# Turning the quantised rows by one transposing DMA per row tile, and loading the first tokens from GpSimd's queue

## Chip, cores and metric

The kernel runs on the 8 NeuronCores of one Trainium2 chip, each core with the same program on its own 1024 rows of the sequence. The metric is the device time of the slowest core in microseconds, as a median of several executions. The time before is 1776.6 us.

## What is computed

One layer on 8192 tokens of width 2048: a gated linear recurrence with an output projection, a layer norm, a feed-forward part with ternary weights (width 8192), and a layer norm again.

```python
i, f, g = x @ Wi.T, x @ Wf.T, x @ Wg.T
a = sigmoid(f)
b = silu(i) * (1 - a)
h = linear_scan(a, b)                    # h[t] = a[t]*h[t-1] + b[t]
xg = h * silu(g)
y = xg * rsqrt(mean(xg**2) + 1e-5) * w_norm
x = layernorm(x + y @ Wo.T)
...
xn = (x - mean(x)) / sqrt(var(x) + 1e-8)
s = 127 / max(abs(xn), axis=-1)
xq = clip(round(s * xn), -128, 127) / s
p = silu(xq @ sign(Wg).T) * (xq @ sign(Wu).T)
out = layernorm(x + p @ sign(Wd).T)
```

## The kernel before

Everything is written by hand, a program for each engine, with semaphores between them. Each engine runs its program strictly in order.

Projection (0 to about 407 us). Each core takes its 1024 tokens and 128 before them as 16 tiles of 128 input channels (`XS`, float32, from the input `xt`), which VectorE casts to bf16 (`XB`). The loop over `e` takes 16 blocks of 128 output channels. For block 0, TensorE goes through the input tiles in the outer loop as they come, with float32 weights `W0` that ScalarE casts to `WT[0]` in four quarters. From block 1 on, the weights come through four staging slots `STG` of 128x1024 float32 that SP loads in the fixed order of a table (`L_F`, `L_G`, `L_I`, `L_WO`), each slot when it has been emptied. VectorE casts the `f` and `i` weights, ScalarE the `g` and `wo` weights. The tanh `TH` of block `e` (ScalarE) frees the PSUM banks into which TensorE computes `f` of block `e+1`.

Row stage (420 to 546 us). The loop over `t` takes 8 tiles of 128 rows. TensorE makes the output projection in four 128x512 pieces per tile (`o_mm`, five PSUM banks in turn), VectorE adds the residual (`add_rows`) and takes statistics, ScalarE normalises (`X2`), VectorE finds the row maximum, scales, rounds with the magic constant and writes the integers `Q` (one buffer, float16, 128x2048). The integers must lie with channels on the partitions for the next matmuls: that is `XQ`, in 16 blocks of 128x128 per tile. In the kernel before TensorE turns them with the identity `IDB` (`transposes`), into PSUM banks 6 and 7, and ScalarE copies those to `XQ` (`rows_out`). In the same function TensorE multiplies ones by a diagonal `DG` of the row scales, which ScalarE keeps as `RB`. `transposes(t - 2)` stands after the first quarter of tile `t`. `rows_out(t - 1)` stands on ScalarE behind the normalising of tile `t` and, for tiles 3 to 6, behind two sign activations of ternary weights.

Feed-forward (526 us to the end). The first eight `UNITS` are gate and up products on 512 tokens each; units 0 to 3 read the tiles 0 to 3 of `XQ`, units 4 to 7 the tiles 4 to 7, and before unit 4 stands a wait for the last tile. Then 62 rounds of seven products each (a scheme that saves one of eight), and after each eight of them the down projection. SP's queue loads the weights through the same four slots.

Of the kernel before, what the change touches and what calls it, by code (L numbers as in the profile page):

```python
# [126 lines left out]
def build_nc():  # L127
# [3 lines left out]
    xn = nc.dram_tensor("xn", [T, D], F32, kind="ExternalInput").ap()  # L131
    wf = nc.dram_tensor("wf", [NC_, 128, D], F32, kind="ExternalInput").ap()
# [7 lines left out]
    idb_in = nc.dram_tensor("idb", [128, 128], F16, kind="ExternalInput").ap()  # L140
# [4 lines left out]
    with ctx:  # L145
# [10 lines left out]
        pe_r, pe_o, pe_t, pe_rb = (sem(n) for n in ("pe_r", "pe_o", "pe_t", "pe_rb"))  # L156
# [29 lines left out]
        IDB = at("IDB", [128, 128], F16, 0)  # L186
# [39 lines left out]
        W0 = [at(f"W0{j}", [128, D], F32, r2 + 73728 + 8192 * j) for j in range(3)]  # L226
# [48 lines left out]
        def sync_program(sync):  # L275
            sync.dma_start(out=IDB[:], in_=idb_in[:, :]).then_inc(cin, 16)
            sync.dma_start(out=IDF[:], in_=idf_in[:, :]).then_inc(cin, 16)
            sync.dma_start(out=WN[:], in_=wn_in[:, :]).then_inc(cin, 16)
            for q in range(4):
                for j, src in enumerate((wf, wi, wg)):  # L280
                    sync.dma_start(out=W0[j][:, 512 * q:512 * q + 512],
                                   in_=src[0, :, 512 * q:512 * q + 512]
                                   ).then_inc(w_first[q], 16)
                for c in range(4 * q, 4 * q + 4):
                    sync.dma_start(out=XS[:, c * TW:(c + 1) * TW],  # L285
                                   in_=xt[c]).then_inc(x_in[c], 16)
# [76 lines left out]

        def tensor_program(tensor):
# [100 lines left out]
            for n, (kind, j, half) in enumerate(UNITS):  # L465
                i = -2 if kind == "g" else -1
                if n == 1:
                    transposes(NT - 2)
# [635 lines left out]
```

## Time and profile before

| | before |
|---|---|
| median of 3 runs | 1776.6 us (1776.56 to 1777.38) |
| profiled execution, its own time | 1776.13 us |
| its span on the slowest core (core 5) | 1774.6 us |
| spans of the 8 cores | 1766.5 to 1774.6 us |
| TensorE busy | 1718.8 us, 97% |
| VectorE busy | 1018.1 us, 57% |
| ScalarE busy | 751.0 us, 42% |
| GpSimd busy | 0.2 us |

The profile is one execution on the slowest core. Busy time of TensorE counts matmuls as they lie in its pipeline, so it is read together with its gaps. The chain that ended last is followed back from the last instruction.

### The profile page before, as it was taken

The numbers are of one execution on the slowest core, as the hardware profiler recorded it, in microseconds if no ns is written. First come the engines' busy times: TensorE is split into PE (matmuls) and PEld (weight loads), VectorE is DVE, ScalarE is ACT, GpSimd is POOL, SyncE is SP. The second block draws the span as 40 slices with busy tenths as digits, with TensorE's granted clock in tenths as the row PEclk, the third lists the DMA queues.
The fourth block names the chain that finished last, engine by engine and source line by source line (L and its number), as shares of the span: only waits on it lengthen the run. The fifth ranks groups of instructions, "written<-read, shape, count | busy, mean of one in ns | idle before, by whom it ended". The sixth has DMA issues, their size and how long they took to land.

```text
span 1774.6 us, 24541 instructions; the slowest of 8 cores (1766.5 to 1774.6 us)
## 1 busy us (share of the span) xinstructions
PE 1718.8 (97%) x8368; PEld 794.6 (45%) x8368; DVE 1018.1 (57%) x1275; ACT 751.0 (42%) x905; POOL 0.2 (0%) x4
## 2 busy tenths in 40 slices
PE   3899999999999999999999999999999999999997
PEld 1344444444444444444444444444444444444443
DVE  1343344435887754665575566566557556755677
ACT  1333333332346632660562275066237507614733
POOL 0000000000000000000000000000000000000000
PEclk9899999999999999999999999999999999999999
DMA  8665555551345842770584287067338607824723
GB/s 225 209 223 187 183 186 187 186 174 60 99 151 158 279 133 60 237 244 30 177 262 131 72 247 252 1 215 244 110 95 255 220 1 236 261 74 137 241 88 152
DMA packets 81049, 296.36 MB, mean 167 GB/s; under 512 B 9248, under 2 KB 9376, under 8 KB 80032
## 3 DMA queue, kind: packets, MB, share of 16 engines
q1 hardware_dynamic: 80928, 294.79, 52.9%
q8 instruction: 70, 1.15, 0.3%
q14 instruction: 51, 0.42, 0.1%
HBM read 286.37 MB, written 8.39 MB: 166 GB/s over the span
## 4 chain that ended last, share of the span: by engine, by line
PE 82%; DMA 6%; DVE 4%; issue 3%; ACT 2%; SPq 2%; DVEq 0%; ACTq 0%
PE PS L500 32%; PE PS L547 22%; PE PS L413 6%; PE PS L370 6%; PE PS L368 6%; PE PS L376 3%; PE PS L374 3%; DMA STG<-fu 3%; DMA STG<-fg 2%; ACT A L913 2%; PE PS L366 2%; PE PS L484 1%; DMA XS<-xt 1%; DVE X L839 1%; SPq L285 1%
## 5 line engine op out<-in xcount | busy, mean ns | idle before, releaser
L547 PE MATMUL PS<-WD,P 128*128 128x512 fp8e4 x2048 | 443.9, 379 | 1.3 <-issue 0.2
L547 PEld LDWEIGHTS PS<-WD,P 128*128 128x128 bf16 x2048 | 199.6, 98 | 245.7 <-issue 6.9
L839 DVE SCALAR_TENSOR_TENSOR X<-PS,RS,X 128x512 f32<-128x512 f32 x256 | 191.7, 749 | 193.7 <-PE PS L547 193.2
L913 ACT ACTIVATE A<-STG 128x1024 fp8e4<-128x1024 f32 x256 | 265.5, 1049 | 59.9 <-DMA STG<-fu 31.7
L500 PE MATMUL PS<-XQ,A 128*128 128x512 f16 x992 | 234.3, 379 | 6.4 <-DVE P L813 6.4
L500 PE MATMUL PS<-XQ,S 128*128 128x512 f16 x992 | 234.3, 379 | 0.3 <-DVE XQ L772 0.3
L500 PE MATMUL PS<-BT,A 128*128 128x512 f16 x992 | 234.2, 379 | 0.0
L980 ACT COPY PS<-PS 128x512 f32<-128x512 f32 x62 | 35.6, 575 | 404.1 <-PE PS L500 404.1
L370 PE MATMUL PS<-XB,WT 128*128 128x512 bf16 x512 | 198.8, 388 | 0.0
L368 PE MATMUL PS<-XB,WT 128*128 128x512 bf16 x512 | 198.7, 388 | 0.0
L500 PEld LDWEIGHTS PS<-XQ,A 128*128 128x128 fp8e4 x992 | 96.2, 98 | 125.9 <-issue 11.7
L500 PEld LDWEIGHTS PS<-XQ,S 128*128 128x128 fp8e4 x992 | 97.0, 98 | 117.6 <-issue 0.8
L500 PEld LDWEIGHTS PS<-BT,A 128*128 128x128 fp8e4 x992 | 97.1, 98 | 117.0 <-issue 0.4
L366 PE MATMUL PS<-XB,WT 128*128 128x128 bf16 x512 | 113.8, 222 | 34.9 <-DVE XB L586 32.2
L913 ACT ACTIVATE WD<-STG 128x1024 fp8e4<-128x1024 f32 x128 | 134.6, 1055 | 21.7 <-DMA STG<-fd 21.6
L500 PE MATMUL PS<-BT,S 128*128 128x512 f16 x496 | 117.2, 379 | 0.2 <-ACT PS L973 0.2
L958 ACT ACTIVATE GT<-TG 128x512 f16<-128x512 f32 x124 | 75.8, 622 | 86.9 <-DVE TG L792 73.5
L413 PE MATMUL PS<-WO,Y 128*128 128x512 bf16 x512 | 111.8, 379 | 0.0
L374 PE MATMUL PS<-XB,WT 128*128 128x512 bf16 x256 | 98.8, 386 | 0.0
L376 PE MATMUL PS<-XB,WT 128*128 128x512 bf16 x256 | 98.7, 385 | 0.0
L366 PEld LDWEIGHTS PS<-XB,WT 128*128 128x128 bf16 x512 | 51.0, 100 | 99.4 <-issue 41.8
L738 DVE TENSOR_TENSOR A<-A,A 128x1024 fp8e4<-128x1024 fp8e4 x62 | 75.6, 1219 | 12.5 <-ACT A L913 12.3
(91 smaller groups left out, 1380.7 us busy)
## 6 DMA issues: line engine op xcount, KB each, us to landing
STG<-fg SPq DMA_DIRECT2D x128, 512.0 KB, 5.6
STG<-fu SPq DMA_DIRECT2D x128, 512.0 KB, 5.8
STG<-fd SPq DMA_DIRECT2D x128, 512.0 KB, 5.7
STG<-wo SPq DMA_DIRECT2D x32, 512.0 KB, 7.8
STG<-wf SPq DMA_DIRECT2D x30, 512.0 KB, 6.5
STG<-wg SPq DMA_DIRECT2D x30, 512.0 KB, 8.2
STG<-wi SPq DMA_DIRECT2D x30, 512.0 KB, 5.9
XS<-xt SPq DMA_DIRECT2D x16, 576.0 KB, 20.1
```

The source lines that it names most:

```text
L366: tensor.matmul(ps[:, 0:WIN], lhsT, xb(c, 0, WIN), start=(c == 0), stop=(c == NC_ - 1))
L368: tensor.matmul(ps[:, WIN:WIN + 512], lhsT, xb(c, WIN, 512), start=(c == 0), stop=(c == NC_ - 1))
L370: return tensor.matmul(ps[:, WIN + 512:TW], lhsT, xb(c, WIN + 512, 512), start=(c == 0), stop=(c == NC_ - 1))
L374: tensor.matmul(PG[:, 0:512], lhsT, xb(c, WIN, 512), start=(c == 0), stop=(c == NC_ - 1))
L376: return tensor.matmul(PG[:, 512:1024], lhsT, xb(c, WIN + 512, 512), start=(c == 0), stop=(c == NC_ - 1))
L413: return tensor.matmul(bank(n % 5), y_tiles[:, t, c, :], WO[:, c * D + 512 * o:c * D + 512 * o + 512], start=(c == 0), stop=(c == NC_ - 1))
L500: mm = tensor.matmul(bank(into), tile(weights, c), moving[:, :, c, :], start=(first and c == 0), stop=(c == 7), skip_group_check=True)
L547: return tensor.matmul(bank(5 + m % 3), P[:, k * T + 128 * t:k * T + 128 * t + 128], WD[:, k * D + 512 * o:k * D + 512 * o + 512], start=( ...
L738: vector.tensor_add(S1[i % 2][:], a[2][:], a[3][:], saturate=False).then_inc(v_s1, 1)
L839: vector.scalar_tensor_tensor(x2_part(t, o), bank(5 + m % 3), RS[:, t:t + 1], x2_part(t, o), ALU.mult, ALU.add).then_inc(v_acc, 1)
L913: scalar.activation(dst, STG[load % SLOTS][:], AF.Sign, saturate=False).then_inc(s_free, 1)
L958: scalar.activation(dst[:], src[:], AF.Silu).then_inc(s_silu, 1)
```

## The change

It has two parts. In the row stage the 16 transposes per tile leave TensorE, and ScalarE's two copies per tile too; in the place of the copies ScalarE issues one transposing DMA from `Q` to `XQ`, and all that waited for the transposes (`pe_t`) or the copies waits for this DMA (`s_xq`, now 16 per tile). At the start the weights of block 0 are laid out by the host as four contiguous pieces (`w0`), which SP issues first. The 16 tiles of x go out on GpSimd's queue. The loads of block 1 on SP wait for x tiles 11 and 15, and VectorE casts the first `f` weights ahead of its wait for the tanh.

```diff
         def sync_program(sync):
-            sync.dma_start(out=IDB[:], in_=idb_in[:, :]).then_inc(cin, 16)
+
+            for q in range(4):
+                sync.dma_start(out=W0[q][:], in_=w0[q]).then_inc(w_first[q], 16)
             sync.dma_start(out=IDF[:], in_=idf_in[:, :]).then_inc(cin, 16)
             sync.dma_start(out=WN[:], in_=wn_in[:, :]).then_inc(cin, 16)
-            for q in range(4):
-                for j, src in enumerate((wf, wi, wg)):
-                    sync.dma_start(out=W0[j][:, 512 * q:512 * q + 512],
-                                   in_=src[0, :, 512 * q:512 * q + 512]
-                                   ).then_inc(w_first[q], 16)
-                for c in range(4 * q, 4 * q + 4):
-                    sync.dma_start(out=XS[:, c * TW:(c + 1) * TW],
-                                   in_=xt[c]).then_inc(x_in[c], 16)
...
+                    if e == 0:
+                        sync.wait_ge(x_in[NC_ - 5], 16)
                     for h in range(2):
                         stage(L_F[e + 1, h], wf[e + 1, :, cols(h)])
+                    if e == 0:
+                        sync.wait_ge(x_in[NC_ - 1], 16)
...
+        def gpsimd_program(gpsimd):
+            for c in range(NC_):
+                gpsimd.dma_start(out=XS[:, c * TW:(c + 1) * TW], in_=xt[c]).then_inc(x_in[c], 16)
...
-            def transposes(t):
-                tensor.wait_ge(v_q, t + 1)
-                if t >= 1:
-                    tensor.wait_ge(s_xq, 2 * t)
-                for k in range(2):
-                    dst = bank(6 + k).bitcast(F16)
-                    for c in range(8):
-                        tr = tensor.transpose(dst[:, 128 * c:128 * c + 128],
-                                              Q[:, 1024 * k + 128 * c:1024 * k + 128 * c + 128],
-                                              IDB[:])
-                    tr.then_inc(pe_t, 1)
+            def scales(t):
+
                 tensor.wait_ge(v_dg, t + 1)
...
-            tensor.wait_ge(s_xq, NT)
+            tensor.wait_ge(s_xq, 16 * 4)
...
-                    transposes(NT - 1)
-                    tensor.wait_ge(s_xq, 2 * NT)
+                    scales(NT - 1)
+                    tensor.wait_ge(s_xq, 16 * NT)
...
+            cast(L_F, 1, 0, pe_f)
             for e in range(NC_):
                 vector.wait_ge(s_th, e + 1)
...
                 if t >= 1:
-                    vector.wait_ge(pe_t, 2 * t)
+                    vector.wait_ge(s_xq, 16 * t)
                 vector.tensor_scalar(Q[:], T1[:], MAGIC, 127.0, ALU.subtract,
                                      ALU.min).then_inc(v_q, 1)
...
-                for k in range(2):
-                    scalar.wait_ge(pe_t, 2 * t + k + 1)
-                    scalar.copy(XQ[:, t * D + 1024 * k:t * D + 1024 * k + 1024],
-                                bank(6 + k).bitcast(F16)).then_inc(s_xq, 1)
+                scalar.wait_ge(v_q, t + 1)
+                scalar.dma_start_transpose(out=xq_tiles[:, t, :, :], in_=Q[:]).then_inc(s_xq, 16)
                 scalar.wait_ge(pe_rb, t + 1)
                 scalar.copy(RB[:, 128 * t:128 * t + 128], bank(5)[:, 0:128]).then_inc(s_rb, 1)
```

On ScalarE, in the row stage at tile 3 and its neighbour, the program held this before (`SD`, `X_75` and `V_60` are the deviation, the normalising and the second deviation of a tile, `A_...` a sign activation from a staging slot):

```order
155 L917 ACTIVATE SD<-MV,EPS 128x1 [waits v_mv]
156 L922 ACTIVATE X_75<-X_75,NMR,RSTD 128x2048 [waits v_nmr]
157 L927 ACTIVATE V_60<-V_60,EPS 128x1 [waits v_v2]
158 L913 ACTIVATE A_103<-STG_120 128x1024 [waits staged2]
159 L913 ACTIVATE A_104<-STG_121 128x1024 [waits staged3]
160 L934 COPY XQ<-PS 128x1024 [waits pe_t] x2
161 L937 COPY RB<-PS 128x128 [waits pe_rb]
```

and in the changed kernel:

```order
155 L911 ACTIVATE SD<-MV,EPS 128x1 [waits v_mv]
156 L916 ACTIVATE X_74<-X_74,NMR,RSTD 128x2048 [waits v_nmr]
157 L921 ACTIVATE V_59<-V_59,EPS 128x1 [waits v_v2]
158 L907 ACTIVATE A_103<-STG_120 128x1024 [waits staged2]
159 L907 ACTIVATE A_104<-STG_121 128x1024 [waits staged3]
160 L927 DMA_TRANSPOSE XQ<-Q 128x16x128 [waits v_q]
161 L929 COPY RB<-PS 128x128 [waits pe_rb]
```

The DMA stands at the very place of the two copies, and nothing around it moved.

On VectorE, at the end of the first block's casts, this stood before (`WT_67` is the `f` weight of block 1, `WT_68` its `i` weight):

```order
19 L586 CAST XB<-XS 128x1152 [waits x_in15]
20 L601 TENSOR_SCALAR A<-TH 128x1152 [waits s_th]
21 L596 CAST WT_67<-STG_118 128x1024 [waits staged0]
22 L596 CAST WT_67<-STG_119 128x1024 [waits staged1]
23 L607 SCALAR_TENSOR_TENSOR SI<-TH,SI 128x1152 [waits s_si]
```

and this in the changed kernel (the same `f` weight is called `WT_66` there):

```order
19 L579 CAST XB<-XS 128x1152 [waits x_in15]
20 L589 CAST WT_66<-STG_118 128x1024 [waits staged0]
21 L589 CAST WT_66<-STG_119 128x1024 [waits staged1]
22 L595 TENSOR_SCALAR A<-TH 128x1152 [waits s_th]
23 L601 SCALAR_TENSOR_TENSOR SI<-TH,SI 128x1152 [waits s_si]
```

The two casts moved ahead of the first instruction that waits for the tanh.

On SP the changed program begins as follows (`W_87` to `W_90` are the four pieces of `w0`), where the program before had x and weights in turn:

```order
1 L277 DMA W_87<-w 128x1536
2 L277 DMA W_88<-w 128x1536
3 L277 DMA W_89<-w 128x1536
4 L277 DMA W_90<-w 128x1536
5 L278 DMA IDF<-idf 128x128
6 L279 DMA WN<-wn 128x16
7 L291 DMA STG_118<-wf 128x1024 [waits x_in11]
8 L291 DMA STG_119<-wf 128x1024
9 L291 DMA STG_120<-wg 128x1024 [waits x_in15]
10 L291 DMA STG_121<-wg 128x1024
```

The 16 loads of x are gone from this queue and stand alone on GpSimd's.

## Rows read from the trace of the kernel before

**Rows 1.** The page: its first line, and the chain that ended last by engine.
```profile
span 1774.6 us, 24541 instructions; the slowest of 8 cores (1766.5 to 1774.6 us)
...
PE 82%; DMA 6%; DVE 4%; issue 3%; ACT 2%; SPq 2%; DVEq 0%; ACTq 0%
```

**Rows 2.** Table by stretch: busy per engine, then TensorE's clock, DMA share, GB/s.
```profile
0.00:10.00 10.00, 0.00 (x0) 0.00 (x0) 0.18 (x3) 1.28 (x1) 0.20 (x4) 1.00 0.54 79
10.00:50.00 40.00, 21.38 (x77) 8.92 (x78) 8.54 (x12) 4.97 (x9) 0.00 (x0) 0.84 0.95 272
50.00:60.00 10.00, 6.39 (x28) 2.64 (x27) 2.35 (x4) 1.66 (x3) 0.00 (x0) 0.84 0.65 222
```

**Rows 3.** DMA issues, 0 to 70 us: count, KB each, median us to landing.
```profile
XS<-xt SPq DMA_DIRECT2D x16, 576.0 KB, 20.1
...
IDB<-idb SPq DMA_DIRECT2D x1, 32.0 KB, 1.8
```

**Rows 4.** Timelines of VectorE, ScalarE and TensorE: start, length, instruction, idle before.
```profile
56.91 0.76 DVE L586 CAST XB<-XS 128x1152 bf16<-128x1152 f32 x1 [6.32 <-DMA XS<-xt]
...
61.14 0.76 DVE L586 CAST XB<-XS 128x1152 bf16<-128x1152 f32 x1 [0.63 <-DMA XS<-xt]
...
66.37 1.29 DVE L596 CAST WT<-STG 128x1024 bf16<-128x1024 f32 x2
...
64.46 1.13 ACT L878 ACTIVATE TH<-PS 128x1152 f32<-128x1152 f32 x1 [7.31 <-PE PS L370]
...
67.91 0.22 PE L366 MATMUL PS<-XB,WT 128*128 128x128 bf16 x1 [2.63 <-DVE WT L596]
```

**Rows 5.** Timeline of TensorE in the row stage: the transposes of two tiles.
```profile
499.90 1.06 PE L424 MATMUL PS<-IDB,Q 128*128 128x128 f16 x16
...
514.88 1.06 PE L424 MATMUL PS<-IDB,Q 128*128 128x128 f16 x16
515.77 0.44 PE L431 MATMUL PS<-DG,ONES 128*128 128x128 f32 x2
```

**Rows 6.** Timeline of VectorE: `Q` of tiles 1, 5, 6 and 7.
```profile
452.01 1.23 DVE L697 TENSOR_SCALAR Q<-T 128x2048 f16<-128x2048 f32 x1 [0.18 <-DVE T L692]
...
509.45 1.23 DVE L697 TENSOR_SCALAR Q<-T 128x2048 f16<-128x2048 f32 x1 [0.17 <-DVE T L692]
...
523.82 1.23 DVE L697 TENSOR_SCALAR Q<-T 128x2048 f16<-128x2048 f32 x1 [0.18 <-DVE T L692]
...
538.17 1.23 DVE L697 TENSOR_SCALAR Q<-T 128x2048 f16<-128x2048 f32 x1 [0.17 <-DVE T L692]
```

**Rows 7.** VectorE's groups, 420 to 546 us: busy us, mean ns, idle before.
```profile
L661 DVE SCALAR_TENSOR_TENSOR X<-PS,RR,STG 128x512 f32<-128x512 f32 x32 | 23.7, 740 | 1.2 <-issue 0.4 <-DVE RR L637 0.3
```

**Rows 8.** Timeline of TensorE: last transposes, and units 4 on.
```profile
541.39 1.06 PE L424 MATMUL PS<-IDB,Q 128*128 128x128 f16 x16
...
545.43 15.66 PE L484 MATMUL PS<-XQ,A 128*128 128x512 f16 x64 [2.71 <-ACT XQ L934]
```

**Rows 9.** Timeline of ScalarE: the copies of tiles 0, 4, 5, 6 and 7.
```profile
447.34 1.90 ACT L934 COPY XQ<-PS 128x1024 f16<-128x1024 f16 x2
...
506.67 1.89 ACT L934 COPY XQ<-PS 128x1024 f16<-128x1024 f16 x2
...
521.03 1.89 ACT L934 COPY XQ<-PS 128x1024 f16<-128x1024 f16 x2
...
534.90 1.93 ACT L934 COPY XQ<-PS 128x1024 f16<-128x1024 f16 x2
...
543.28 1.91 ACT L934 COPY XQ<-PS 128x1024 f16<-128x1024 f16 x2
```

**Rows 10.** DMA issues, 420 to 560 us.
```profile
STG<-xn SPq DMA_DIRECT2D x12, 512.0 KB, 3.8
STG<-fg SPq DMA_DIRECT2D x9, 512.0 KB, 5.3
```

**Rows 11.** DMA issues of the whole kernel, on the page.
```profile
STG<-fu SPq DMA_DIRECT2D x128, 512.0 KB, 5.8
```

More of the change, by code:

```diff
@@ L131, in build_nc @@
     xn = nc.dram_tensor("xn", [T, D], F32, kind="ExternalInput").ap()
+    w0 = nc.dram_tensor("w0", [4, 128, 1536], F32, kind="ExternalInput").ap()
     wf = nc.dram_tensor("wf", [NC_, 128, D], F32, kind="ExternalInput").ap()
@@ L155, in build_nc @@
         pe_f, pe_i, pe_g = sem("pe_f"), sem("pe_i"), sem("pe_g")
-        pe_r, pe_o, pe_t, pe_rb = (sem(n) for n in ("pe_r", "pe_o", "pe_t", "pe_rb"))
+        pe_r, pe_o, pe_rb = (sem(n) for n in ("pe_r", "pe_o", "pe_rb"))
         pe_first, pe_b12, pe_down = sem("pe_first"), sem("pe_b12"), sem("pe_down")
@@ L184, in at @@
             return nc.alloc_sbuf_tensor_at(name, shape, dtype, offset=base + offset)
-        IDB = at("IDB", [128, 128], F16, 0)
         IDF = at("IDF", [128, 128], F32, 256)
@@ L225, in build_nc @@
         XS = at("XS", [128, NC_ * TW], F32, r2)
-        W0 = [at(f"W0{j}", [128, D], F32, r2 + 73728 + 8192 * j) for j in range(3)]
+        W0 = [at(f"W0{q}", [128, 1536], F32, r2 + 73728 + 6144 * q) for q in range(4)]
         Y = at("Y", [128, NT * D], BF16, r2)
@@ L449, in tensor_program @@
                 o_mm(n, NC_ - 1).then_inc(pe_o, 1)
-            tensor.wait_ge(cin, 48)
             tensor.wait_ge(s_sg, NC_)
@@ L460, in tensor_program @@
                     if o == 0 and t >= 2:
-                        transposes(t - 2)
-            tensor.wait_ge(s_xq, NT)
+                        scales(t - 2)
+            tensor.wait_ge(s_xq, 16 * 4)
             for n, (kind, j, half) in enumerate(UNITS):
@@ L467, in tensor_program @@
                 if n == 1:
-                    transposes(NT - 2)
+                    scales(NT - 2)
                 if n == 4:
-                    transposes(NT - 1)
-                    tensor.wait_ge(s_xq, 2 * NT)
+                    scales(NT - 1)
+                    tensor.wait_ge(s_xq, 16 * NT)
                 if n < 4:
@@ L602, in vector_program @@
                                      ALU.add).then_inc(v_a, 1)
-                if e + 1 < NC_:
+                if 1 <= e < NC_ - 1:
                     cast(L_F, e + 1, 0, pe_f)
@@ L703, in vector_program @@
                 if t == 0:
-                    vector.wait_ge(cin, 48)
+                    vector.wait_ge(cin, 32)
                 else:
@@ L757, in vector_program @@
             first(3)
-            vector.wait_ge(s_xq, 2 * NT)
+            vector.wait_ge(s_xq, 16 * NT)
             vector.tensor_sub(summed(BT1), block(0, 1), block(0, 0)).then_inc(v_t, 1)
@@ L867, in scalar_program @@
             scalar.preload_act_table_set("silu_and_others")
-            scalar.wait_ge(cin, 48)
             for q in range(4):
-                scalar.wait_ge(w_first[q], 48)
+                scalar.wait_ge(w_first[q], 16)
                 for j in range(3):
                     scalar.copy(WT[0][j][:, 512 * q:512 * q + 512],
-                                W0[j][:, 512 * q:512 * q + 512]).then_inc(s_c0, 1)
+                                W0[q][:, 512 * j:512 * j + 512]).then_inc(s_c0, 1)
+            scalar.wait_ge(cin, 32)
             for e in range(NC_):
@@ L1056, in build_nc @@
             blk.sync(sync_program)
+            blk.gpsimd(gpsimd_program)
             blk.tensor(tensor_program)
@@ L1090 @@
             np.asarray(L0_attn_w_norm, np.float32).reshape(NC_, 128).T),
-        idb=np.eye(128, dtype=np.float16),
         idf=np.eye(128, dtype=np.float32))
+    shared["w0"] = np.ascontiguousarray(
+        np.stack([shared[n][0].reshape(128, 4, 512) for n in ("wf", "wi", "wg")], axis=2)
+        .transpose(1, 0, 2, 3).reshape(4, 128, 1536))
     in_maps = []
```

1 line of the change is left out of this document (removed).

## The prediction

> **What bounds the kernel now.** I read the page first. TensorE carries 82% of the chain that ended last, and what is left is spread over small pieces [rows 1]. So a gain or a loss must come from a place where TensorE stands still. The edits touch two such places: the first 68 us, and the hand-over from the output projection to the first feed-forward units at 420 to 546 us.
>
> The start. In the table by stretch the DMA engines are 95% busy from 10 to 50 us at 272 GB/s, but only 54% busy at 79 GB/s in the first 10 us [rows 2]. The list of DMA issues shows 16 tiles of x with 576 KB each, in one queue with the weights, and 20.1 us from issue to landing [rows 3]. VectorE's timeline shows how the stretch ends. The last group of four tiles is cast from 56.91 on, one in 1.4 us, the last at 61.14. The tanh that ends the first channel block starts at 64.46, VectorE casts the next block's forget weights behind it, and TensorE waits 2.63 us for that cast and goes on at 67.91 [rows 4]. The start is bound by DMA up to 57 us, and after that by a tail of casts and matmuls over four tiles that came together.
>
> The row stage. TensorE's transposes of consecutive tiles start at 499.90 and 514.88, so a row tile takes it 14.98 us: the 16 transposes 0.89 us (514.88 to 515.77), and behind them a small float32 matmul that spreads the scales and 64 output matmuls [rows 5]. VectorE writes the integers `Q` of consecutive tiles at 509.45 and 523.82, so its own chain turns in 14.37 us [rows 6]. Its adds, which read TensorE's results, stood idle 1.2 us in total over 32 of them [rows 7]. So through the stage VectorE's chain is hardly ever held by TensorE: it starts late, and paces itself. It is this chain that brings out the last `Q` at 538.17 [rows 6]. TensorE finishes unit 3 at 541.39, transposes, and then stands idle 2.71 us until ScalarE has copied the last integers; unit 4 starts at 545.43 [rows 8].
>
> **The change part by part.**
>
> *Transposes leave TensorE.* 8 times 0.89 us, 7.1 us. Worth nothing in the sum. TensorE would need 14.09 us per tile, but VectorE still takes 14.37, and unit 4 needs the last tile's integers, which are not written earlier. TensorE would be ready for unit 4 some 5 to 7 us sooner and wait there longer. If I am wrong on that, it is 7.1 us of gain (a rival below).
>
> *ScalarE's 16 copies leave too*, 1.89 us for two of them [rows 9]. ScalarE waits in this stage, so that alone is nothing. What matters is what stands in their place.
>
> *The DMA and its two waits.* Before, VectorE could write `Q` of tile t once TensorE had read tile t-1 (`pe_t`). Now it waits for `s_xq`, until the DMA of tile t-1 has landed. The transposing DMA stands where the copies stood in ScalarE's program, behind the normalising of tile t and behind the two sign activations that tiles 3 to 6 have. So it is issued late, and what stands between its issue and the next write of `Q` in the trace is short:
> - tile 1: the copies start at 447.34, `Q` is written at 452.01: 4.67 us [rows 6, 9]. Tile 2 is alike.
> - tile 6: 521.03 against 523.82, 2.79 us; tiles 3, 4 and 5 the same within 0.01 us (tile 5: 506.67 against 509.45) [rows 6, 9].
> - tile 7: 534.90 (behind a table load) against 538.17, 3.27 us [rows 6, 9].
> - the last one: the copies start at 543.28 behind the second silu, and unit 4 starts at 545.43: 2.15 us [rows 8, 9].
>
> Call L the time from issue to landing. Whatever L has over each of these is lost, and lost for good, as VectorE's chain is in order: behind the waiting `Q` stand the scales, three adds and the statistics of the next tile, and behind those ScalarE's normalising and the next DMA. TensorE, which waits for the adds to free its banks, is the next to be late. The loss is 2(L - 4.67) + 4(L - 2.79) + (L - 3.27) + (L - 2.15), each bracket at least zero; for L over 4.67 that is 8L - 25.9.
>
> L is in no row. From below: 1.8 us, the landing of the 32 KB identity [rows 3], which would cost nothing. From above: 20.1 us, the x tiles in a full queue [rows 3], 135 us. The nearest rows are plain copies of the same 512 KB: 3.8 us in this stage for `xn` and 5.3 for `fg` [rows 10], 5.8 for `fu` over the whole kernel [rows 11]. At 3.8 the loss is 6.2 us, at 5.3 16.5, at 5.8 20.5. I take 5.8, the slowest of these: the transfers of tiles 3 to 6 go out just when the sign activations free two staging slots, whose 1 MB of loads goes out beside them, and no row lets me think that a turned copy is quicker than a plain one. The term is +20.5 us.
>
> The Trainium skill, Advanced Engine Details and Errata, "X-Bar Transpose (TRN2)", holds that transposing DMAs are as fast as regular ones; by that rule L is what a plain copy takes, the 3.8 to 5.8 us above, and the loss 6 to 20 us. The skill's VectorE: DVE Perf Modes, "The three transpose paths", gives 1309 ns for one 128x128 through the DMA crossbar; sixteen in a row would be an estimated 21 us, and the sum by it 142 us. No row here shows a transposing DMA.
>
> *The start.* The first weights come in four contiguous 768 KB loads on SP's queue and all of x on GpSimd's, both from the first microsecond on; staging of the next block is held until x tile 11 (`x_in[11]`) and tile 15 have landed. The bytes are the same: 9.4 MB of x and 3.1 MB of weights. By [rows 2], 0.8 MB came by 10 us and 10.9 MB more by 50; the remaining 0.9 MB at 222 GB/s take until 54.1. The two forget loads (1.05 MB) may run beside the last four tiles, 3.9 us at 272 GB/s. So the last tile lands between 54.1 and 58.0, but no longer in a group of four. Adding its cast (0.76) and the 2.56 us from the last cast's end to the tanh as before [rows 4] gives a tanh at 57.4 to 61.3 in place of 64.46: 3.2 to 7.1 us, middle 5.1. The cast of the forget weights is moved ahead of the tanh, so TensorE goes on 1.14 us behind the tanh's start (65.6 in the old times) and not at 67.91: 2.3 us. Together 7.4 us. The ends: nothing, if issue from GpSimd is slow; and 14 us, if contiguous loads lift the first 10 us from 79 to 272 GB/s (1.9 MB more, 7 us). The rest of the projection is TensorE without a break, so what is won here stays won.
>
> *Nothing else.* The identity is no longer loaded (1.8 us of an otherwise idle queue).
>
> Sum: +20.5 - 7.4 = +13 us. The profiled execution took 1776.13 us around a span of 1774.6, and the median of the runs is 1776.6, half a microsecond more; so 1789.6 us.
>
> **The rivals.**
> 1. *Forecast: a transposing DMA is about as slow as a plain load, and VectorE and unit 4 wait for it.* L from 4.8 to 9 us: 1781 to 1815 us. Chance 0.46.
> 2. *It is much slower* (L over 9, up to 20 us): each tile's period is then 11.6 us + L and the stage stretches to twice its length; 1815 to 1904 us. For it: 128 rows turn into 16 blocks whose pieces are small, and nothing here shows their rate. Against: nothing. Chance 0.14.
> 3. *The other side: it lands in under 3.8 us.* Then only the last two gaps bite, 2 us or so, and the start decides: 1776.6 + 2 - 8.5 = 1770 us, from 1762 (no loss, start 14) to 1773. The mechanism is the short L alone, and it decides once 8L - 25.9, or its shorter form, falls under the gain of the start, at L about 4. For it: 512 KB at 300 GB/s is 1.7 us on top of 1.8 for a small one. Chance 0.21.
> 4. *TensorE sets the stage's end after all*, and 7.1 us come on top of the start with small L: 1762 us. Against it the 1.2 us of idle time. Chance 0.05.
> 5. *Even*: L near 4.3 with a start of 8 to 10 us. 1776 us, chance 0.14.
>
> Inside 1 to 5: GpSimd's queue may be the slow part. If each descriptor list waits for VectorE's casts (16 of 0.76 us, 12 us at most), the 7.4 us of the start are gone and the forecast is 1797. The skill's SBUF — State Buffer, "The DVE blocks DMA trap", says that a float32 copy of VectorE locks GpSimd out while it writes descriptors; it is why I give the start 7 and not 14.
>
> **How the numbers follow.** What a measurement of this kernel can tell from no change is about 0.2%, 3.6 us. Rivals 1 and 2 are slower by more (0.60), rivals 3 and 4 faster (0.26), rival 5 within (0.14). The predicted time is rival 1's. The range 1768 to 1820 leaves out the slow two thirds of rival 2 and the fast end of 3 and 4, near 0.17 together; the forecast's own range is 1781 to 1815.
>
> **What the profile after would show.** `Q` of tiles 1 to 7 should wait for the `XQ` DMA: about 1 us at tiles 1 and 2, 3 at tiles 3 to 6, 2.5 at tile 7, and unit 4 should start L behind its issue. VectorE's period should be near 17 us at tiles 3 to 6. The first tanh should start between 57 and 61 us, and TensorE go on within 1.5 us of it. I am wrong if the DMAs land in under 4 us or over 9, if `Q` doesn't wait, or if x tiles from GpSimd come more than 3 us apart.

## The result: 0.3% faster, where a loss of 0.7% was forecast

| | before | after |
|---|---|---|
| median of 13 runs each | 1776.56 us | 1769.81 us |
| ratio after to before | | 0.9967, 95% interval 0.9958 to 0.9976 |
| profiled execution, its own time | 1776.13 us | 1770.81 us |
| span of the slowest core | 1774.6 us | 1769.3 us |

The ratio is worth 5.9 us of gain, against 13 us of loss in the forecast: its sign was wrong. Some executions on the chip were disturbed, so every ratio here, and every time given with an experiment, is of undisturbed executions alone.

The page after begins as follows (its first line, and the chain that ended last by engine):

```profile
span 1769.3 us, 24195 instructions; the slowest of 8 cores (1758.0 to 1769.3 us)
...
PE 71%; DMA 10%; DVE 9%; issue 5%; ACT 3%; ACTq 1%; POOL 0%; DVEq 0%; SPq 0%; POOLq 0%
```

Against [rows 1] the chain holds more DMA, 10% for 6%, and less TensorE. Yet the time is shorter, so the shares alone don't tell the sign. The stages do.

**The start.** This is the table by stretch of the kernel after, core 4 (busy us per engine, then TensorE's granted clock, the DMA share and GB/s):

```profile
0.00:10.00 10.00, 0.00 (x0) 0.00 (x0) 0.18 (x3) 2.94 (x4) 8.63 (x20) 1.00 0.72 190
10.00:50.00 40.00, 27.37 (x125) 10.95 (x128) 13.36 (x18) 5.31 (x10) 0.05 (x1) 1.00 0.94 300
50.00:60.00 10.00, 8.39 (x50) 3.96 (x48) 3.32 (x3) 3.92 (x4) 0.00 (x0) 1.00 0.94 258
60.00:70.00 10.00, 7.15 (x29) 3.40 (x31) 4.83 (x7) 5.40 (x5) 0.00 (x0) 0.66 0.78 243
```

Against [rows 2], the first 10 us move bytes at 190 GB/s in place of 79, and the next 40 us at 300 in place of 272. The DMA share of those 40 us is the same (0.94 and 0.95). The gain of the first 10 us shows on every core, 186 to 221 GB/s for 79 to 112. That of the next 40 us is smaller than this pair of cores makes it look: 289 to 300 GB/s over the 8 cores, for 272 to 295 before. TensorE ran at a granted clock of 1.00 (2.4 GHz) there, and between 60 and 70 us the granted clock fell to a mean of 0.66 after TensorE had stood still (below).

The timelines of the kernel after show where it ends, on GpSimd, VectorE, ScalarE and TensorE of core 4:

```profile
1.57 8.48 POOL L364 DMA_DIRECT2D XS<-xt  x16 [0.87 <-POOLq L128]
...
48.01 0.76 DVE L579 CAST XB<-XS 128x1152 bf16<-128x1152 f32 x1 [2.35 <-DMA XS<-xt]
...
49.66 1.13 ACT L872 ACTIVATE TH<-PS 128x1152 f32<-128x1152 f32 x1 [27.95 <-PE PS L373]
53.40 1.05 ACT L879 CAST WT<-STG 128x1024 bf16<-128x1024 f32 x1 [2.60 <-DMA STG<-wg]
...
50.94 0.22 PE L369 MATMUL PS<-XB,WT 128*128 128x128 bf16 x1 [0.45 <-ACT TH L872]
62.80 0.27 PE L369 MATMUL PS<-XB,WT 128*128 128x128 bf16 x1 [3.90 <-DVE WT L589]
```

GpSimd has issued all 16 x loads 10.05 us from the span's start (1.57 + 8.48). The last x tile is cast at 48.01, alone and no longer in a group of four, and the tanh starts at 49.66. As a median over the 8 cores the tanh starts at 49.9 us in place of 63.0, so 13.1 us earlier. TensorE goes on 1.28 us behind the tanh's start, as forecast. But 2.9 us of it are given back by the row stage. TensorE waits 3.90 us for the `i` weights of block 1 at 62.80 (1.7 to 5.3 us by core), because the `g` weights land late and ScalarE's casts of them wait for that (53.40). When the row stage begins (VectorE's first reciprocal `RR`), the lead is 10.2 us: 411.0 for 421.2.

**The row stage.** ScalarE at tile 3, core 4 of the kernel after (`ACTq` is ScalarE's queue, which sends out its DMAs):

```profile
461.71 2.10 ACT L916 ACTIVATE X<-X,NMR,RSTD 128x2048 f32<-128x2048 f32 x1 [0.63 <-DVE NMR L642]
462.29 3.25 ACTq L927 DMA_TRANSPOSE XQ<-Q  x1
...
463.90 1.99 ACT L907 ACTIVATE A<-STG 128x1024 fp8e4<-128x1024 f32 x2
```

This is the line that decides the case. In ScalarE's program the transposing DMA stands *behind* the two sign activations (order rows 158 to 160 of the change). In the trace it goes out at 462.29, only 0.58 us after the normalising has started and 1.61 us *before* the sign activations start. So the DMA doesn't wait until the activations ahead of it have run.

It does wait until their semaphores have come. The `Q` that it copies was complete at 455.44 (454.21 + 1.23, below), and its own wait is for nothing else, yet it left only at 462.29. The last wait ahead of it in the program is that of the second deviation, for VectorE's `V`:

```profile
461.79 0.16 DVE L672 TENSOR_TENSOR V<-VA,RSTD 128x1 f32<-128x1 f32 x1
```

That ended at 461.95, and the DMA went out 0.34 us later. It is the same for all but the last DMA of every core: 0.33 or 0.34 us behind the end of `V` where two sign activations stand between, and 0.16 to 0.19 us where none does.

VectorE's `Q` of tiles 2 to 7 of the same core:

```profile
454.21 1.23 DVE L691 TENSOR_SCALAR Q<-T 128x2048 f16<-128x2048 f32 x1 [0.18 <-DVE T L686]
470.85 1.23 DVE L691 TENSOR_SCALAR Q<-T 128x2048 f16<-128x2048 f32 x1 [2.45 <-DMA XQ<-Q]
487.78 1.23 DVE L691 TENSOR_SCALAR Q<-T 128x2048 f16<-128x2048 f32 x1 [2.74 <-DMA XQ<-Q]
502.15 1.23 DVE L691 TENSOR_SCALAR Q<-T 128x2048 f16<-128x2048 f32 x1 [0.18 <-DVE T L686]
516.51 1.23 DVE L691 TENSOR_SCALAR Q<-T 128x2048 f16<-128x2048 f32 x1 [0.17 <-DVE T L686]
530.87 1.23 DVE L691 TENSOR_SCALAR Q<-T 128x2048 f16<-128x2048 f32 x1 [0.18 <-DVE T L686]
```

Only two of seven wait for the DMA, on the core with the most such waits. Five other cores have one wait each, of 0.21 to 2.35 us, and two have none. Where it doesn't wait, VectorE's period is 14.36 us, as in [rows 6]. The gap from the DMA's issue to the next `Q` is then 6.3 us (502.15 less 495.85, the issue of that tile), and 6.4 or 6.5 at tiles 1, 2 and 7. It is not 2.79.

How long the DMA takes shows in the view of tile `XQ`, 440 to 545 us, and in the list of DMA issues of 410 to 560 us (count, KB each, median us to landing):

```profile
DMA to landing us min/median/max: 4.3/4.4/8.8
```

```profile
STG<-xn SPq DMA_DIRECT2D x12, 512.0 KB, 3.7
STG<-fg SPq DMA_DIRECT2D x10, 512.0 KB, 5.8
STG<-fu SPq DMA_DIRECT2D x8, 512.0 KB, 5.5
...
XQ<-Q ACTq DMA_TRANSPOSE x8, 4.4
```

It lies between the plain copies of the same size. The medians of the 8 cores are 4.3 to 4.8 us, the slowest landings 5.6 to 8.8.

At the end of the stage, TensorE of core 4:

```profile
532.88 0.77 PE L425 MATMUL PS<-DG,ONES 128*128 128x128 f32 x2 [3.54 <-DVE DG L701]
540.01 16.74 PE L477 MATMUL PS<-XQ,A 128*128 128x512 f16 x64 [6.36 <-DMA XQ<-Q]
```

In [rows 8] TensorE stood idle for 2.71 us before unit 4. Now it is 6.36 (6.4 to 6.9 by core). That is the room which the transposes left, and nothing was won by it. The last `Q` to unit 4 takes 9.1 us (540.01 less 530.87) in place of 7.26 (545.43 less 538.17 in [rows 6, 8]). And the 64 matmuls behind the idle stretch take 16.74 us, for 15.66.

The last DMA isn't sent when its `Q` is complete either, at 532.10 (530.87 + 1.23). It stands behind the second silu in ScalarE's program, which waits for VectorE's `TG`, and goes out with it, 3.4 us later:

```profile
535.44 0.63 ACT L950 ACTIVATE GF<-TG 128x512 f16<-128x512 f32 x1 [1.49 <-DVE TG L717]
535.51 1.80 ACTq L927 DMA_TRANSPOSE XQ<-Q  x1
```

From there to unit 4 it is 4.5 us, the DMA's landing. Issued ahead of the two silus, it could have gone out at once; no run tried that.

The stages together, as medians over the 8 cores:

| | before | after | change |
|---|---|---|---|
| first tanh | 63.0 | 49.9 | -13.1 |
| start of the row stage | 421.2 | 411.0 | -10.2 |
| from there to unit 4 | 122.8 | 125.4 | +2.6 |
| unit 4 to the end | 1226.2 | 1227.6 | +1.4 |

That is -6.2 us (-10.2 + 2.6 + 1.4), and 5.9 were measured.

### The profile page after: what moved, and what is told of

It reads as the page before. It is cut to its first block, busy times and chain, and to the rows that moved or that the text cites. A ratio compares the mean times of both kernels' runs of the same rounds, so it can differ in the third digit from the quotient of the medians.

```text
span 1769.3 us, 24195 instructions; the slowest of 8 cores (1758.0 to 1769.3 us)
## 1 busy us (share of the span) xinstructions
PE 1709.3 (97%) x8189; PEld 785.0 (44%) x8240; DVE 1018.1 (58%) x1275; ACT 737.6 (42%) x889; POOL 8.7 (0%) x20
## 3 DMA queue, kind: packets, MB, share of 16 engines
q8 instruction: 69, 1.13, 0.3%
## 4 chain that ended last, share of the span: by engine, by line
PE 71%; DMA 10%; DVE 9%; issue 5%; ACT 3%; ACTq 1%; POOL 0%; DVEq 0%; SPq 0%; POOLq 0%
PE PS L493 28%; PE PS L540 22%; PE PS L373 6%; PE PS L371 5%; DMA STG<-fu 3%; PE PS L379 3%; PE PS L377 3%; DMA STG<-fg 3%; DMA XS<-xt 2%; ACT A L907 2%; PE PS L369 1%; DVE X L833 1%; DMA XQ<-Q 1%; DVE X L655 1%; DVE A L732 1%
## 5 line engine op out<-in xcount | busy, mean ns | idle before, releaser
L373 PE MATMUL PS<-XB,WT 128*128 128x512 bf16 x512 | 196.6, 384 | 1.6
L371 PE MATMUL PS<-XB,WT 128*128 128x512 bf16 x481 | 184.9, 384 | 0.0
L493 PEld LDWEIGHTS PS<-XQ,A 128*128 128x128 fp8e4 x992 | 96.1, 98 | 125.4 <-issue 12.2
L379 PE MATMUL PS<-XB,WT 128*128 128x512 bf16 x252 | 96.0, 381 | 0.3
L377 PE MATMUL PS<-XB,WT 128*128 128x512 bf16 x251 | 95.6, 381 | 0.2
L732 DVE TENSOR_TENSOR A<-A,A 128x1024 fp8e4<-128x1024 fp8e4 x62 | 75.6, 1219 | 13.1 <-ACT A L907 13.1
## 6 DMA issues: line engine op xcount, KB each, us to landing
XS<-xt POOLq DMA_DIRECT2D x16, 576.0 KB, 26.7
```

The lines of the kernel that those rows point to most:

```text
L371: tensor.matmul(ps[:, WIN:WIN + 512], lhsT, xb(c, WIN, 512), start=(c == 0), stop=(c == NC_ - 1))
L373: return tensor.matmul(ps[:, WIN + 512:TW], lhsT, xb(c, WIN + 512, 512), start=(c == 0), stop=(c == NC_ - 1))
L377: tensor.matmul(PG[:, 0:512], lhsT, xb(c, WIN, 512), start=(c == 0), stop=(c == NC_ - 1))
L379: return tensor.matmul(PG[:, 512:1024], lhsT, xb(c, WIN + 512, 512), start=(c == 0), stop=(c == NC_ - 1))
L493: mm = tensor.matmul(bank(into), tile(weights, c), moving[:, :, c, :], start=(first and c == 0), stop=(c == 7), skip_group_check=True)
L732: vector.tensor_add(S1[i % 2][:], a[2][:], a[3][:], saturate=False).then_inc(v_s1, 1)
```

## The experiments

**1. Turning alone, and the start alone.** `e1_turn_only` is the kernel before with the transposing DMA and its waits. `e2_start_only` is the changed kernel with TensorE's transposes and ScalarE's copies put back:

```diff
-                scalar.wait_ge(v_q, t + 1)
-                scalar.dma_start_transpose(out=xq_tiles[:, t, :, :], in_=Q[:]).then_inc(s_xq, 16)
+                for k in range(2):
+                    scalar.wait_ge(pe_t, 2 * t + k + 1)
+                    scalar.copy(XQ[:, t * D + 1024 * k:t * D + 1024 * k + 1024],
+                                bank(6 + k).bitcast(F16)).then_inc(s_xq, 1)
```

> The kernel before with the transposing DMA in place of the transposes and copies, and nothing of the new start. Theory: ScalarE's queue sends the DMA out while its earlier activations still run, it lands in 4.3 us, and only where loads on SP's queue run beside it (to 8.8 us) does Q wait; with the last gap that is 2 us on a quiet core and up to 7 on the worst, so 1778 to 1783 us, ratio 1.001 to 1.004. Rival: the 7.1 us that TensorE saves come back and the DMA is hidden, 1770 us. Rival, the recorded forecast: 20 us slower, 1797.

> The changed kernel with TensorE's transposes and ScalarE's copies put back, so only the new start is left. Theory: the start alone is worth 10 to 16 us by core (RR at 406 to 412 us in place of 420 to 423) and the turning DMA costs some of it, so this is the faster one: 1764 us, against 1769.8 for the changed kernel. Rival: the DMA is a gain too, and this one is slower than the changed kernel, 1772 or more.

Measured: turning alone 1782.47 us for 1775.96, ratio 1.0036 (1.0023 to 1.0049), 6.4 us slower. The start alone 1763.18 us, ratio 0.9931 (0.9919 to 0.9943), 12.2 us faster. Together they make 5.8 us of gain, and the whole change showed 5.9. So the parts add up, and the change is a good half and a bad one. The forecast had the sign of both right, and both sizes wrong: +20.5 for +6.4, and -7.4 for -12.2.

With turning alone TensorE of core 1 waits for the last DMA as in the changed kernel:

```profile
548.65 11.61 PE L474 MATMUL PS<-XQ,A 128*128 128x512 f16 x47 [6.38 <-DMA XQ<-Q]
```

Its stage from the first `RR` to unit 4 is 2.8 us longer than before (125.6 for 122.8, medians). The rest of the 6.4 us lies in no stage that was changed. The row stage begins 1.3 us later than in the kernel before (422.6 for 421.2), though no instruction ahead of it differs, and from unit 4 to the end the medians agree (1226.0 for 1226.2). The profiled execution was the fastest of this kernel, 1780.59 us for a median of 1782.47, so it shows less than the whole loss. So 2.8 us of the 6.4 are explained and some 3.6 stay open.

**2. Is it the place of the issue?** `e4_issue_late` forces the place that the prediction took for granted. ScalarE's queue waits until the activations ahead of the DMA have ended:

```diff
                 scalar.wait_ge(v_q, t + 1)
+                scalar.wait_ge(s_s2, min(t + 2, NT))
+                if t + 1 in FIRST_SETS:
+                    i, part = FIRST_SETS[t + 1]
+                    scalar.wait_ge(s_free, emptied(L_A[i, part + 1]))
                 scalar.dma_start_transpose(out=xq_tiles[:, t, :, :], in_=Q[:]).then_inc(s_xq, 16)
```

> The changed kernel with two semaphore waits on ScalarE that hold each DMA until the second deviation and the sign activations ahead of it have ended, where the recorded prediction had put its issue. Theory: the issue moves from about 0.5 us after the start of the normalising to 2 to 4 us after that; with 4.3 us and more to landing each of tiles 3 to 6 then waits 1.5 us or more, tile 7 one, and the kernel is 7 us or more slower than the changed one, 1777 or above. Rival: it is not the place of the issue but the time to landing alone, and nothing changes (1770).

Measured: 1787.55 us, ratio 1.0065 (1.0052 to 1.0077). That is 11.5 us slower than before and 17.4 us slower than the changed kernel (1.0065 less 0.9967, of 1776 us). ScalarE at tile 3 of its slowest core, 6:

```profile
461.68 2.09 ACT L916 ACTIVATE X<-X,NMR,RSTD 128x2048 f32<-128x2048 f32 x1 [0.63 <-DVE NMR L642]
...
463.87 1.99 ACT L907 ACTIVATE A<-STG 128x1024 fp8e4<-128x1024 f32 x2
465.93 5.74 ACTq L931 DMA_TRANSPOSE XQ<-Q  x1
```

and its VectorE, tiles 3 and 6:

```profile
473.85 1.23 DVE L691 TENSOR_SCALAR Q<-T 128x2048 f16<-128x2048 f32 x1 [5.48 <-DMA XQ<-Q]
...
532.62 1.23 DVE L691 TENSOR_SCALAR Q<-T 128x2048 f16<-128x2048 f32 x1 [5.93 <-DMA XQ<-Q]
```

The activations start within 0.03 us of the times that core 4 of the changed kernel has, and the DMA goes out 3.64 us later. Now all of tiles 3 to 6 wait, 4.98 to 5.93 us each, and the stage to unit 4 grows on this core from 122.8 us before to 145.7: +22.9, where the prediction's sum was +20.5. So the late place costs about what the prediction said, but partly by luck, as two errors in its sum cancel. At tiles 3 to 6 the DMA took 7.9 us from issue to the next `Q` (473.85 less 465.93) and not 5.8, so these four lost 21.0 us where 12.0 had been put. At tiles 1, 2 and 7 there was no loss, where 4.8 us had been put (2 x 1.13 and 2.53), and the last DMA cost 1.9 us for 3.65. The added waits don't hold the last DMA longer, and leave the one ahead of the `Q` of tile 7 a gap of 4.5 us, where the recorded place has 3.27. So it is for tiles 3 to 6 that this run puts the DMA at the recorded place.

The late place also made the DMAs slower: the median landings are 6.6 to 7.4 us by core, for 4.3 to 4.8 in the changed kernel. They now go out behind the loads into the two slots that the sign activations empty, on this core at 465.93 behind loads issued from 464.98 on. In the changed kernel these loads are issued 2.7 us behind the DMA (465.01 for 462.29). So the run shows what the place costs with all that follows from it, and not the shorter gap alone.

**3. Is the one `Q` buffer the cost?** `e3_two_q` gives the integers a second buffer, with a semaphore for each, so that VectorE need not wait for the DMA of the tile before:

```diff
-                if t >= 1:
-                    vector.wait_ge(s_xq, 16 * t)
-                vector.tensor_scalar(Q[:], T1[:], MAGIC, 127.0, ALU.subtract,
+                if t >= 2:
+                    vector.wait_ge(s_xq2[t % 2], 16 * (t // 2))
+                vector.tensor_scalar(QB[t % 2][:], T1[:], MAGIC, 127.0, ALU.subtract,
                                      ALU.min).then_inc(v_q, 1)
```

> The changed kernel with two buffers for Q (the second in the room of SQ, which is free by then), so that VectorE waits for the DMA of two tiles before. Theory: the Q waits of 2.5 us (one or two on some cores, none on others) go, the wait of unit 4 stays; 1 to 5 us under the changed kernel, near 1767, and less spread between cores. Rival: the loss is all in the last DMA, no change.

Measured: 1768.33 us, ratio 0.9954 (0.9942 to 0.9966), against 0.9967 (0.9958 to 0.9976) for the changed kernel. The intervals overlap. The waits of `Q` are gone on every core, and the stage to unit 4 is still 2.3 us longer than before (125.1 for 122.8). What is left is the last DMA, who waited for `XQ` on the profiled core (us, times):

```profile
  PE PS L481: 6.4, 1
```

The ratios differ by 2.3 us, which is within the noise. So the lone buffer costs at most a few microseconds, and the term that stays is the last DMA ahead of unit 4, for which a second buffer does nothing.

**4. Do the loads beside it make the DMA slow?** `e9_signs_small` cuts the eight loads of ternary weights in the row stage to 128x16 each. It leaves most of those weights out, so its time is that of a smaller work.

```diff
                     i, part = FIRST_SETS[t]
-                    signs(i, part)
-                    signs(i, part + 1)
+                    small(i, part)
+                    small(i, part + 1)
```

> The changed kernel with the eight loads of ternary weights in the row stage cut from 128x1024 to 128x16, so those weights are left out of the computation. Theory: a transposing DMA lands in 4.3 us when it has the engines to itself and in up to 8.8 beside the 1 MB of those loads; without them all of tiles 2 to 5 land in under 5 us and no Q waits. Rival: the late landings come from its own descriptors (its issue takes 1.4 to 3.2 us), and stay.

Measured, in a single run: 1767.49 us. No core waits at tiles 3 to 5 any more. Two cores still wait at tile 6, 2.35 and 1.99 us; on core 0 that is

```profile
514.84 1.23 DVE L701 TENSOR_SCALAR Q<-T 128x2048 f16<-128x2048 f32 x1 [2.35 <-DMA XQ<-Q]
```

whose DMA went out at 506.38, with full loads of `fd` issued behind it from 509.10 on. On six cores the slowest landing is 5.5 to 5.9 us, and on those two 8.4 and 8.0. But these loads of `fd` go out 2.7 us behind the same DMA on all 8 cores, and only two of them were slow. So taking the sign loads away took away the waits at tiles 3 to 5, and full loads 2.7 us behind the DMA are still not enough to make it slow. What else it takes is not shown; experiment 2, where loads go out just ahead of it, has all four slow.

**5. What is the start's gain made of?** `e8_w0_strided` keeps all of the changed start but loads the weights of block 0 as before, from the rows of the three matrices:

```diff
-                sync.dma_start(out=W0[q][:], in_=w0[q]).then_inc(w_first[q], 16)
+                for j, src in enumerate((wf, wi, wg)):
+                    sync.dma_start(out=W0[q][:, 512 * j:512 * j + 512],
+                                   in_=src[0, :, 512 * q:512 * q + 512]
+                                   ).then_inc(w_first[q], 16)
```

`e7_x_on_sp` keeps the contiguous weights and puts x back on SP's queue, four tiles behind each piece:

```diff
                 sync.dma_start(out=W0[q][:], in_=w0[q]).then_inc(w_first[q], 16)
+                for c in range(4 * q, 4 * q + 4):
+                    sync.dma_start(out=XS[:, c * TW:(c + 1) * TW], in_=xt[c]).then_inc(x_in[c], 16)
...
-            for c in range(NC_):
-                gpsimd.dma_start(out=XS[:, c * TW:(c + 1) * TW], in_=xt[c]).then_inc(x_in[c], 16)
```

> The changed kernel with the first weights loaded as before, in 12 strided loads of 256 KB, with x on GpSimd's queue. Theory: two queues do it, the layout does little: the tanh at 50 to 53 us, the time within 2 us of the changed kernel's. Rival: rows of 2 KB halve the rate while they last, the tanh comes at 57 or later and the kernel takes 1776.

> The changed kernel with x back on SP's queue, in the old order (a quarter of the weights, then four x tiles), the weights contiguous as changed. Theory: it is the second queue that fills the DMA engines in the first 10 us (190 GB/s against 79) and brings the x tiles one by one; on one queue the tanh goes back towards 60 us and the kernel to 1775 or more. Rival: the contiguous layout of the weights is what filled the engines, the tanh stays near 51 and the time near 1770.

Measured: strided weights 1778.92 us for 1776.79, ratio 1.0012 (1.0002 to 1.0022). With the layout undone 8 us of the gain are gone (1.0012 less 0.9967). x on SP's queue 1767.32 us, ratio 0.9948 (0.9931 to 0.9966): nothing is lost by it. The table by stretch of the kernel with strided weights, core 0:

```profile
0.00:10.00 10.00, 0.00 (x0) 0.00 (x0) 0.18 (x3) 1.28 (x1) 8.64 (x20) 1.00 0.61 99
10.00:50.00 40.00, 18.81 (x74) 7.29 (x76) 7.60 (x10) 5.82 (x11) 0.01 (x1) 0.92 0.92 264
```

and of the one with x on SP's queue, core 0:

```profile
0.00:10.00 10.00, 0.50 (x3) 0.26 (x4) 0.94 (x4) 2.94 (x4) 0.20 (x4) 1.00 0.79 222
10.00:50.00 40.00, 29.05 (x129) 11.78 (x130) 13.45 (x18) 6.10 (x10) 0.00 (x0) 0.91 0.94 294
```

The rate goes with the layout and not with the queue. With rows of 2 KB it is 99 and 264 GB/s when GpSimd issues x, and 79 and 272 when SP does [rows 2]; with contiguous rows of 6 KB it is 190 and 300, or 222 and 294. Over all cores the first 10 us have 79 to 141 GB/s with the one layout and 175 to 227 with the other. Layout here means all that the edit changes: rows of 2 KB at a pitch of 8 KB in twelve loads, or contiguous rows of 6 KB in four. The row's length, the pitch and the number of loads were not taken apart. The tanh follows on core 0 of the one and of the other:

```profile
60.55 1.13 ACT L875 ACTIVATE TH<-PS 128x1152 f32<-128x1152 f32 x1 [9.74 <-PE PS L376]
```

```profile
47.44 1.13 ACT L873 ACTIVATE TH<-PS 128x1152 f32<-128x1152 f32 x1 [8.75 <-PE PS L374]
```

The rest of the start's 12.2 us, some 4, is what the other edits bring over turning alone when the weights are strided (1.0036 less 1.0012, 4.3 us, give or take 3). With contiguous weights none of them shows a gain when it is taken away, and x on GpSimd's queue rather costs. All of `w0` then goes out at once beside x, and TensorE's first matmul starts at 13.5 to 14.7 us over the 8 cores; with x in turn on SP's queue it starts at 9.5 to 11.1. Queue and order changed together there, so which of the two it is stays open.

The Trainium skill, DMA: Bandwidth & Descriptors, "Issuing engines are not separate DMA queues", states that loads from several engines share the same 16 DMA engines, and that a second issuer only saves time on the sequencer. By that rule, moving x to GpSimd gives no bandwidth, and the runs agree: 190 GB/s from GpSimd's queue and 222 from SP's in the first 10 us.

**6. The two small edits of the start.** `e5_g_early` takes away SP's hold on x tile 15 ahead of the `g` weights, and `e10_cast_back` puts the cast of the first `f` weights back behind the tanh:

```diff
-                    if e == 0:
-                        sync.wait_ge(x_in[NC_ - 1], 16)
```

```diff
-            cast(L_F, 1, 0, pe_f)
...
-                if 1 <= e < NC_ - 1:
+                if e + 1 < NC_:
```

> The changed kernel without the hold of SP's queue at x tile 15, so the g weights of block 1 go out behind the f weights, at x tile 11. Theory: in the changed kernel they go out at 47.98 and land at 53.4, ScalarE's program stands on them ahead of the silu, and TensorE waits 3.9 to 5.3 us for the i weights behind that; without the hold that wait goes, the last x tiles come up to 2 us later, net 2 to 4 us under the changed kernel, near 1767. Rival: the 1 MB beside the last x tiles costs as much as it gives, 1770.

> The changed kernel with VectorE's cast of the first f weights put back behind the tanh. Theory: the recorded 2.3 us, as the wait of TensorE behind the tanh comes back (0.45 us to about 2.7), and part of it is given back at the wait for the i weights, since that chain runs through ScalarE's g casts and not through this one: 0 to 2 us over the changed kernel. Rival: nothing at all, because the i weights set the pace.

Measured: 0.9955 (0.9942 to 0.9969) without the hold, 0.9946 (0.9926 to 0.9966, from two executions) with the cast put back; both overlap the changed kernel's interval. Without the hold TensorE waits less for the `i` weights of block 1, on core 5:

```profile
61.31 0.22 PE L367 MATMUL PS<-XB,WT 128*128 128x128 bf16 x1 [0.38 <-DVE WT L587]
```

It waits at most 0.64 us on any core, for 1.7 to 5.3. So that wait comes from the hold. The row stage begins at 404.4 to 407.5 us there, for a median of 411.0, but the whole time is only 2 us shorter, within the intervals. In the profiled execution the rest is given back in the feed-forward: on its slowest core unit 4 to the end takes 1235.7 us, where the same core of the changed kernel takes 1225.8, and TensorE waits there nine times for VectorE's product `P`, 8.6 us in all, for four times and 2.9 us. Why is open.

With the cast put back, TensorE waits 1.7 to 2.6 us behind the tanh again, as the prediction had it. But the wait for the `i` weights, 1.7 to 5.3 us in the changed kernel, is gone on six cores and 1.1 and 1.4 us on the other two. So the 2.3 us are there as a wait and not in the time, as if the one wait had stood in for the other.

**7. The best of both.** `e12_best_hold` keeps the contiguous weights, the hold and the moved cast, puts x on SP's queue, and has the transposes on TensorE again. `e11_best` is the same without the hold. Their edits are those of experiments 1, 5 and 6.

> What the runs point to: TensorE's transposes and ScalarE's copies, contiguous first weights, x in turn with them on SP's queue, the f cast ahead, and no hold at x tile 15. Theory: the start of the one-queue run (tanh at 46 to 49 us), no loss in the row stage, and the i weights in time: 1761 us, 3 under the start alone (1764.1). Rival: the parts of the start overlap and it stays at 1764.

> The same with the hold at x tile 15 kept. Theory: TensorE waits 4 us for the i weights of block 1, so 1 to 3 us slower than without the hold, 1763. Rival: no difference, the time goes to another core or another wait.

Measured: 1758.9 us for 1775.42, ratio 0.9907 (0.9892 to 0.9922) with the hold, and 0.9906 (0.9889 to 0.9922) without it. That is 16.5 us faster than the kernel before and about 11 faster than the changed one. The hold makes no difference. Against `e2_start_only` (0.9931) x in turn on SP's queue is worth 4.3 us, and between the changed kernel and `e7_x_on_sp` 3.4. Each pair's intervals meet or overlap, but both point the same way, and so do the tanh (45.1 to 47.6 us, for 49.5 to 52.0) and the first 10 us of the profile, core 6:

```profile
span 1756.7 us, 24536 instructions; the slowest of 8 cores (1749.1 to 1756.7 us)
```

```profile
0.00:10.00 10.00, 0.08 (x2) 0.11 (x3) 0.94 (x4) 2.94 (x4) 0.20 (x4) 1.00 0.72 204
10.00:50.00 40.00, 28.95 (x131) 12.17 (x131) 13.36 (x18) 6.10 (x10) 0.00 (x0) 0.91 0.95 306
```

TensorE has its first work in them. With 3 to 5 executions of each, the few microseconds between these kernels are likely and not certain.

## Why the prediction was wrong

**The step that failed: "So it is issued late".** The prediction read the place of the DMA off the program's order, and measured the gaps of 2.79 to 4.67 us from the start of ScalarE's copies in the old trace. But those copies had to wait their turn in the engine. A DMA waits only for the semaphores of what stands ahead of it, and for its own: it left at 462.29, ahead of the activations at 463.90. The true gap is 6.3 to 6.5 us at tiles 1 to 7, and the median landing of 4.3 to 4.8 us fits into it. Experiment 2 shows it: with the DMAs ahead of the `Q` of tiles 3 to 6 sent as late as recorded, the change is 11.5 us slower than before. That this is near the forecast of 13 is luck in part, as the errors named there cancel and the start gave more than its term.

**L, the time to landing, was mis-sized.** 5.8 us were taken, and 4.3 to 4.8 are the medians. The rows at hand held it between 3.8 and 5.8 [rows 10, 11], and I took the slow end. With L at 4.4 the prediction's own formula gives 4 x 1.6 + 1.1 + 2.3, so 9.8 us, and with the start's -7.4 a time near 1779; so L alone would have brought the forecast to even; the place and the start make the rest. With true gaps and a true L only the last bracket stays, 1.9 to 2.1 us from the last `Q` to unit 4 by core, and the single waits where a landing was long. On core 4 two of them bring the stage's loss to 6.7 us (129.5 less 122.8).

The Trainium skill, Advanced Engine Details and Errata, "X-Bar Transpose (TRN2)", has transposing DMAs as fast as regular ones, and the trace agrees: 4.4 us stand between 3.7 for `xn` and 5.8 for `fg`, all 512 KB. The estimate of 21 us that the prediction drew from the Trainium skill, VectorE: DVE Perf Modes, "The three transpose paths", is not what happened. Sixteen blocks in one DMA took 4.4 us, less than four blocks in a row would take at 1309 ns each.

**The start was mis-sized.** -7.4 was forecast and -12.2 measured. The 5.1 us of the earlier tanh were 13.1. The term assumed the old rates [rows 2] for the new layout, and so left the first 10 us at 79 GB/s. They rose to 190, and that was named only as the upper end ("if contiguous loads lift the first 10 us"), with 14 us as its price. What came lies near this end. The 2.3 us of the cast are not to be seen in the time (experiment 6), and 2.9 of the 13.1 us were lost again before the row stage. The reason given for the low middle, that VectorE's casts lock GpSimd out while it writes descriptors, didn't bear here. GpSimd was done with all 16 loads at 10.05 us, and the first cast of x on the core whose rows are shown came at 13.17 us, so the two never met.

**What was right.** The transposes off TensorE are worth nothing: its idle time before unit 4 grew from 2.71 to 6.36 us. VectorE's chain sets the pace, with the same 14.36 us of period. Turning by DMA is a loss in itself, which the start overcomes. TensorE went on within 1.5 us of the tanh. Unit 4 did start L behind the last issue (540.01 less 535.51, 4.5 us). The transfers of tiles 3 to 6 did go out beside the loads, and where they took long it was there.

**Not in the prediction.** Behind the 6.4 us of idle time, the first 64 matmuls of unit 4 take 15.4 to 16.9 us by core, where they took 14.0 to 15.7 behind 2.7 us. On core 5 before, they begin at a granted clock of 1.00, which is 0.50 from 546.4 to 549.4 and then rises again; on core 0, where they take 14.0 us, it stays at 1.00. On core 4 after, it is 0.50 from the start of unit 4 to 545.5, so 5.5 us long. This goes with the 1.4 us more from unit 4 to the end; that it is the whole of it was not shown.

**The rivals.** The time fell into rival 3, in whose name L is under 3.8 us. Its time was right (1762 to 1773) and its mechanism was not: L is 4.4, and it was the gap that was longer. The match is luck. Its sum doesn't hold by itself either: the gaps of 2.79 us bite before that of 3.27 does, and at an L of 3.8 the prediction's own loss is 6.2 us, not 2. Two of the signs of being wrong came. `Q` didn't wait at five of seven tiles on core 4, and at six or seven on the others; and the casts of the first x tiles from GpSimd start 5.0 and 3.2 us apart (13.17, 18.19 and 21.38), though the 16 are 2.3 us apart on average.

**Open.** About 3.6 us of what turning alone costs; what delays a landing; which part of the weights' layout it is; and why VectorE's `P` came late in the feed-forward of experiment 6.

## What to carry to other kernels

In these traces a DMA in ScalarE's program goes out once its own semaphores and those of the instructions ahead of it are there, and not when these instructions have ended. So ask what it waits for and what stands ahead of it: a silu that waits held the last one back for 3.4 us. Where a start is slow, compare GB/s and change the layout of the rows before trying a second queue. Take a change of several parts apart before keeping it: here one part cost 6 us, and the other, with x on the old queue, gives 16.

## What the runs showed of the hardware

- ScalarE's queue sent out a DMA 1.61 us before two activations that stand ahead of it in the program had started (462.29 for 463.90), but 0.34 us after the last semaphore that an instruction ahead of it waits for (461.95), and 6.85 us after its own. Forced behind them, the same DMA's issue lasted 5.74 us in place of 3.25, and over the tiles of that core an issue took 1.33 to 6.22 us.
- A transposing DMA of 128x2048 float16 (512 KB) lands in 4.3 us at best from SBUF to SBUF, and in up to 8.8 in the changed kernel. With full loads of `fd` issued 2.7 us behind it, it landed in at most 5.9 us on six cores, and in 8.0 and 8.4 on two.
- The same bytes of weights in twelve loads of 2 KB rows at a pitch of 8 KB, in place of four contiguous loads, slow the whole start, the x tiles beside them too: x tiles took a median of 37.2 us from issue to landing beside strided weights, and 26.7 beside contiguous ones. These are the rows of the two kernels' issues from 0 to 70 us:

```profile
XS<-xt POOLq DMA_DIRECT2D x16, 576.0 KB, 37.2
```

```profile
XS<-xt POOLq DMA_DIRECT2D x16, 576.0 KB, 26.7
```

- GpSimd issued 16 loads of 576 KB in 8.48 us, about 0.5 us each.
- TensorE kept a granted clock of 1.00 from 10 to 50 us of the changed kernel on core 4, while it was busy only 27.37 of 40 us, in bursts as the x tiles came. Over the 8 cores the mean of that stretch is 0.91 to 1.00 there, 0.79 to 0.84 in the kernel before, and 0.83 to 0.96 with x on SP's queue.
